# A hybrid conv and attention kernel on one core: the group statistics of its first stage in four parts, and TensorE's row sums in two calls

## The chip, the cores and the metric

The kernel runs on one core of a Trainium2 chip. The metric is device time in microseconds (us), the median of several executions. Engines are called TensorE (PE; PEld is its weight load), VectorE (DVE), ScalarE (ACT), GpSimd (POOL) and SyncE (SP, which here only issues transfers).

## The reference

The input is 16 images of 128 channels and 16 x 16 pixels. The part that matters here is the start:

```python
def _gn(v, G=32, eps=1e-05):
    B_, C_, H_, W_ = v.shape
    g = v.reshape(B_, G, C_ // G, H_, W_)
    m = jnp.mean(g, axis=(2, 3, 4), keepdims=True)
    s = jnp.var(g, axis=(2, 3, 4), keepdims=True)
    return ((g - m) / jnp.sqrt(s + eps)).reshape(v.shape)
...
x = x + _L0_conv_ref(_gn(x), L0_conv_f1)
x = x + _L1_conv_ref(_gn(x), ...)
t = _to_tokens(x)
...
```

Each group norm takes mean and variance over 4 neighbouring channels of one image. The first addition is a 3 x 3 filter, the same for every channel. The second group norm needs the image after the filter; the attention behind it (layer norm, 8 heads) works image by image. Behind it, on all tokens, come linear attention, a layer of experts, causal attention and a second layer of experts.

## The kernel before

The first attention stage (`attention_stage`, with `first` true) also holds the filter (class `Filter`). The images lie with channels on the 128 partitions. The filter works in four chunks of 4 images; the attention works in eight pairs of images. Each engine has its own program, and the engines meet by semaphores. An engine runs its program in order, so a wait holds up all that is queued behind it.

**The head.** VectorE takes the statistics of all 16 input images (`group_stats(0)`), and TensorE averages over the groups by a matmul with a block matrix (`group_means`, L318 for means, L321 for variances; the means come back to VectorE at L232, the variances at L239). ScalarE then writes the normed images (`ypad`, L299). The filter is split into a sum along rows and one along columns. Rows of chunks 0 and 2 are done by VectorE (`filter_rows`, L261 and L263), rows of chunks 1 and 3 by TensorE (`sum_rows`, L331, 12 matmul passes a chunk) with a copy by ScalarE (`copy_rows`, L289). All columns are done by VectorE (`filter_columns`, L274 and L276), which also adds the input and so makes `x1`. After its copies ScalarE clears the buffers `split` of queries and keys (L308, eight instructions); SP waits for that, sends ones into them (L164), and waits for their landing before its next transfer.

**The statistics of `x1`** come in two parts: part 1 is chunk 0 (images 0 to 3), part 2 all other images (4 to 15). Each part runs whole: a bn_stats (L226) and a bn_aggr (L229) for every image, the mean by TensorE, four small steps on VectorE (L232 to L235), the variance by TensorE, one small step (L239), and a power on GpSimd (`invert`, L105) that makes the inverse deviation. VectorE waits for TensorE twice in each part. On TensorE part 1's matmuls are queued behind the row sums of both chunks.

**The slots.** Behind the head every engine walks the same list of slots, g = -32 to 207, and each step has an offset to the first slot of its pair: pair q has 16 slots from 16q, one for each head of its two images. For pair q VectorE or GpSimd norms the two images (`norm_first_images`, L682, for pairs 0 and 1; `norm_images`, L564, later), TensorE turns them (`normed_in`, `images_in`, L1008), VectorE takes layer norm statistics (`stats_in`, L697; `aggregate`, L709 and L711), GpSimd the power (L105), and VectorE norms the tokens (`norm_in`, L720). TensorE turns them back (`channels_in`), ScalarE scales them (L890), TensorE projects (`project_q` L1048, `project_k` L1051, `project_v` L1056). ScalarE and VectorE split the products into a high and a low part (L901, `low_part` L736), and SP spreads the parts over `split` (L517). In slot g TensorE makes the scores of one head (`scores`, L1078), and VectorE their row maxima (`peaks`, L747); 14 slots later come the scores that go through the exponential (`keyed_scores`, L1098; `exp`, L915).

Part 2 of the statistics stands at g = -10 (`rest.start`) on VectorE, TensorE and GpSimd, ahead of `normed_in(1)` (g = -10), `stats_in` of pair 1 (g = -9 and -8), `norm_in` of pair 1 (g = -4 to -1) and the first scores (g = 0). TensorE also waits there for all row copies, and for part 2's variances to have left their bank. That bank is `out_bank[1]`, into which `turn_peaks` (g = 8, L1143) is the first to write after it.

## Time and profile before

| | us |
|---|---|
| runs shown: median of 3 | 922.3 |
| lowest and highest of them | 920.26, 924.35 |
| the profiled execution | 916.58 |
| its span, first to last instruction | 914.8 |
| TensorE busy | 689.2 |
| VectorE busy | 538.7 |
| ScalarE busy | 500.0 |
| GpSimd busy | 396.3 |

The profile is of one execution; its times count from its first instruction. An engine's busy time is what its instructions took; the time beside it is waiting. The granted clock of TensorE over the whole span is 0.878 of full. The stage with the change is the first one: its slot 0 begins some 70 us into the span.

### The profile page before, as it was taken

How to read it: one execution, taken by the hardware profiler on the slowest of the kernel's cores; microseconds unless marked ns; L12 is line 12 of the kernel's file. 1: busy time of each engine (PE TensorE's matmuls, PEld its weight loads, DVE VectorE, ACT ScalarE, POOL GpSimd, SP SyncE). 2: the span in 40 equal slices, each digit the busy share in tenths (PEclk: the TensorE clock that was granted, in tenths of full speed). 3: DMA queues.
4: the chain of work that ended last, by engine and by line, in shares of the span. 5: the costliest groups of instructions: out<-in, count | busy, mean ns of one | idle time of the engine just before them, and what ended most of it. 6: DMA issues, size and time to landing. Idle time of an engine off the chain costs nothing. (4 is left out here: it accounts for less than half of the span.)

```text
span 914.8 us, 19380 instructions
## 1 busy us (share of the span) xinstructions
PE 689.2 (75%) x5483; PEld 576.0 (63%) x5484; DVE 538.7 (59%) x1826; ACT 500.0 (55%) x1090; POOL 396.3 (43%) x519
## 2 busy tenths in 40 slices
PE   0647999998747778529993699999998215999963
PEld 0325677766535667419992478877787215999962
DVE  4787788887326787425553577787675221444436
ACT  2632667677625666417761155566566204788846
POOL 4045444431022556425665221155434642888860
PEclk9857999999959898759997699999999656999995
DMA  5033333343035000012213655555542131333319
GB/s 147 0 89 96 101 95 96 97 107 85 2 106 126 18 18 25 24 52 77 69 52 75 148 164 148 142 161 146 150 123 60 38 78 45 96 92 92 92 57 264
DMA packets 111944, 83.61 MB, mean 91 GB/s; under 512 B 23168, under 2 KB 106240, under 8 KB 111872
## 3 DMA queue, kind: packets, MB, share of 16 engines
q1 hardware_dynamic: 103232, 67.72, 28.3%
q0 software_dynamic: 6912, 14.22, 4.8%
q10 hardware_dynamic: 1728, 0.79, 0.4%
q8 instruction: 35, 0.57, 0.3%
q14 instruction: 37, 0.30, 0.1%
HBM read 28.61 MB, written 19.47 MB: 53 GB/s over the span
## 5 line engine op out<-in xcount | busy, mean ns | idle before, releaser
L915 ACT ACTIVATE a_probs<-a_keyed 128x512 f32<-128x512 f32 (+1 forms) x256 | 137.4, 542 | 115.4 <-PE a_keyed L1098 113.3
L2212 POOL DMA_INDIRECT m_y_rows<-m_b_y_now,m_b_answer_at x120 | 117.2, 977 | 57.8 <-issue 46.8
L1078 PE MATMUL a_score<-k_split,q_split 128*128 128x256 f32 (+1 forms) x512 | 137.3, 352 | 2.0 <-DVE a_peak L747 1.8
L2296 PE MATMUL m_b_h<-m_b_xT,m_b_w_now 128*128 128x128 f32 x960 | 130.6, 281 | 0.7 <-ACT m_b_w_now L2238 0.6
L2296 PEld LDWEIGHTS m_b_h<-m_b_xT,m_b_w_now 128*128 128x128 f32 x960 | 120.2, 197 | 1.6 <-issue 1.5
L1098 PE MATMUL a_keyed<-q_split,k_split 128*128 128x256 f32 (+1 forms) x512 | 112.1, 302 | 0.5 <-ACT a_probs L915 0.5
L1861 POOL DMA_INDIRECT m_x_rows<-m_r_rows,m_r_row_to x96 | 94.1, 981 | 41.2 <-issue 22.6
L1078 PEld LDWEIGHTS a_score<-k_split,q_split 128*128 128x128 f32 x512 | 88.1, 197 | 27.8 <-issue 17.4
L747 DVE TENSOR_REDUCE a_peak<-a_score 128x2 f32<-128x512 f32 x128 | 86.2, 685 | 20.4 <-PE a_score L1078 20.0
L747 DVE TENSOR_REDUCE a_chunk_peak<-a_score 128x3 f32<-128x384 f32 x128 | 70.7, 554 | 39.5 <-PE a_score L1078 37.2
L2304 PE MATMUL m_b_y<-m_w_down,m_b_hidT 128*128 x640 | 91.0, 276 | 0.4 <-DVE m_b_y_now L2268 0.3
L1098 PEld LDWEIGHTS a_keyed<-q_split,k_split 128*128 128x128 f32 x512 | 86.0, 193 | 2.6 <-ACT a_probs L915 1.6
L2304 PEld LDWEIGHTS m_b_y<-m_w_down,m_b_hidT 128*128 128x128 f32 x640 | 80.8, 192 | 0.8 <-issue 0.8
L2238 ACT ACTIVATE m_b_w_now<-m_w_in 128x512 f32 x120 | 75.3, 628 | 9.9 <-issue 6.4
L105 POOL TENSOR_TENSOR a_rstd<-a_moments,minus_half 128x4 f32<-128x4 f32 x24 | 25.5, 1061 | 123.4 <-DVE a_moments L711 123.3
L2252 DVE TENSOR_TENSOR m_b_hidT<-m_b_half,m_b_h 128x256 f32<-128x256 f32 x80 | 33.7, 422 | 71.6 <-ACT m_b_half L2231 70.8
L1122 PE MATMUL a_out<-a_probs,a_values 128*32 128x256 f32 (+1 forms) x1024 | 62.3, 361 | 0.5 <-ACT a_probs L915 0.5
L2288 PE MATMUL m_b_x<-ident,m_b_x_now 128*128 128x128 f32 x120 | 33.8, 282 | 34.2 <-DMA m_b_x_now<-m_x_rows 34.2
L105 POOL TENSOR_TENSOR m_r_rstd<-m_r_moments,minus_half 128x4 f32<-128x4 f32 x16 | 16.5, 1032 | 87.8 <-DVE m_r_moments L1903 87.8
L2258 DVE TENSOR_TENSOR m_b_half<-m_b_h,m_bias_up 128x512 f32<-128x512 f32 x40 | 27.7, 692 | 40.2 <-PE m_b_h L2296 40.2
L1073 PE MATMUL a_score<-mask_q,ident_bf 128*128 128x384 bf16 x128 | 43.1, 337 | 8.9 <-DMA k_split<-a_k_low 7.3
L1094 PE MATMUL a_keyed<-mask_k,ident_bf 128*128 128x384 bf16 x128 | 43.0, 336 | 0.8 <-DMA q_split<-a_peak_parts 0.8
(288 smaller groups left out, 1409.1 us busy)
## 6 DMA issues: line engine op xcount, KB each, us to landing
q_split<-a_q_high SPq DMA_DIRECT2D x64, 128.0 KB, 2.4
k_split<-a_k_high SPq DMA_DIRECT2D x64, 128.0 KB, 2.5
q_split<-a_q_low SPq DMA_DIRECT2D x64, 128.0 KB, 2.5
k_split<-a_k_low SPq DMA_DIRECT2D x64, 128.0 KB, 2.4
m_b_x_now<-m_x_rows SPq DMA_DIRECT2D x120, 64.5 KB, 1.8
m_found<-m_y_rows SPq DMA_DIRECT2D x8, 512.0 KB, 7.3
a_probs<-in_x SPq DMA_DIRECT2D x4, 512.0 KB, 5.9
m_w_in<-in_L_ffn_W SPq DMA_DIRECT2D x1, 2048.0 KB
```

Source lines behind the costliest of these rows:

```text
L747: nc.vector.tensor_reduce(to, score_bank[n % 2][:, 0:width].rearrange("p (q k) -> p q k", q=chunks), AXIS.X, ALU.max).then_inc(peaked, 1)
L915: nc.scalar.activation(probs[:, n % HEADS, 0:width], keyed_bank[n % 2][:, 0:width], ACT.Exp, scale=DH ** -0.5).then_inc(probs_ready, 1)
L1073: nc.tensor.matmul(bank[:, 0:width], keep.ident_bf[:], keep.mask_q[:], start=True, stop=False)
L1078: last = nc.tensor.matmul(bank[:, start:stop], split[0][:, buffer, h, tile * P:(tile + 1) * P], split[1][:, buffer, h, 0:keys], start=not ...
L1094: nc.tensor.matmul(bank[:, 0:width], keep.ident_bf[:], keep.mask_k[:], start=True, stop=False)
L1098: last = nc.tensor.matmul(cols, split[1][:, buffer, h, k * P:(k + 1) * P], split[0][:, buffer, h, after:PIXELS], start=not causal, stop=no ...
L1122: last = nc.tensor.matmul(out_bank[p][j * QUAD:(j + 1) * QUAD, half * PIXELS + after:(half + 1) * PIXELS], values[:, q % 2, p * IMG_TILES ...
L1861: pool.indirect_dma_start(out=self.x_rows, out_offset=bass.IndirectOffsetOnAxis(ap=self.row_to[:, k, j:j + 1], axis=0), in_=self.rows[:, k ...
L2212: pool.indirect_dma_start(out=y_rows, out_offset=bass.IndirectOffsetOnAxis(ap=answer_at[i][:], axis=0), in_=y_now[i][:], in_offset=None)\
L2238: nc.scalar.activation(w_now[i % STAGED][:], staged_source(expert, i), ACT.Copy)\
L2296: last = nc.tensor.matmul(bank_h[i % 2][:, cols], w_now[i % STAGED][:, cols], xT[i][:], start=True, stop=True)
L2304: last = nc.tensor.matmul(bank_y[i % 2][:, 0:P], hidT[i][:, j * P:(j + 1) * P], w_down[:, expert(i), j, :].rearrange("p e c -> p (e c)"), ...
```

## The change

- TensorE: `sum_rows` takes one chunk at a time. The order is now row sums of chunk 1, `group_means(1)`, row sums of chunk 3, where both row sums stood ahead of `group_means(1)`.
- The statistics have four parts: part 0 as before, part 1 images 0 to 3, part 2 images 4 to 7, part 3 images 8 to 15.
- `group_stats` is cut into `image_stats` (bn_stats and bn_aggr), `group_spread` (the four small steps behind the mean) and `group_variance` (the one behind the variance), and `group_means` into `mean_of_groups` and `variance_of_groups`.
- Part 2 on VectorE: `image_stats` at g = -10, `group_spread` at -7, `group_variance` at -5. On TensorE: mean at -8, variance at -6. On GpSimd: the power at -2.
- Part 3 on VectorE: two images in each of the slots 0 to 3, behind that slot's peaks; `group_spread` at 5, `group_variance` at 7. On TensorE: mean at 5, variance at 7, each ahead of that slot's scores. On GpSimd: the power at 8.
- TensorE's wait for the row copies moves to g = 0, and its wait for the bank (now for four parts) to g = 8, ahead of that slot's scores.

```diff
--- before.py
+++ after.py
@@ -144,7 +144,8 @@
         self.split_cleared, self.ones_here = mem.sem("split_cleared"), mem.sem("split_ones_here")
         self.link = Chain(mem, "conv_dve")
         self.of_part = [(self.mean1, self.rstd1, slice(0, IMAGES)), (keep.mean2, keep.rstd2, slice(0, CHUNK)),
-                        (keep.mean2, keep.rstd2, slice(CHUNK, IMAGES))]
+                        (keep.mean2, keep.rstd2, slice(CHUNK, 2 * CHUNK)),
+                        (keep.mean2, keep.rstd2, slice(2 * CHUNK, IMAGES))]
 
 
 
@@ -214,29 +215,43 @@
 
 
 
-    def group_stats(self, dve, part):
-        nc, link, stats, moments, gap = self.nc, self.link, self.stats, self.moments, self.gap
+    def image_stats(self, dve, part, some):
+        nc, stats, moments = self.nc, self.stats, self.moments
         source = self.keep.x1 if part else self.xin
-        mean, _, images = self.of_part[part]
-        if part == 2:
+        images = range(IMAGES)[self.of_part[part][2]]
+        if part == 2 and some[0] == images[0]:
             dve.wait_ge(self.rstd_ready, 2)
-        for i in range(IMAGES)[images]:
+        for i in some:
             if part == 0 and i % CHUNK == 0:
                 dve.wait_ge(self.x_loaded[i // CHUNK], 16)
             last = nc.vector.bn_stats(stats[:, i, :], source[:, i, :])
-        link(dve, last)
-        for i in range(IMAGES)[images]:
+        self.link(dve, last)
+        for i in some:
             last = nc.vector.bn_aggr(moments[:, i, :], stats[:, i, :])
-        last.then_inc(self.moments_ready, 1)
+        if some[-1] == images[-1]:
+            last.then_inc(self.moments_ready, 1)
+
+    def group_spread(self, dve, part):
+        nc, link, moments, gap = self.nc, self.link, self.moments, self.gap
+        mean, _, images = self.of_part[part]
         dve.wait_ge(self.mean_ready, part + 1)
         link(dve, nc.vector.tensor_copy(mean[:, images], self.bank[:, images]))
         link(dve, nc.vector.tensor_tensor(gap[:, images], moments[:, images, 0], mean[:, images], ALU.subtract))
         link(dve, nc.vector.tensor_tensor(gap[:, images], gap[:, images], gap[:, images], ALU.mult))
         nc.vector.tensor_tensor(self.spread[:, images], gap[:, images], moments[:, images, 1], ALU.add)\
             .then_inc(self.spread_ready, 1)
+
+    def group_variance(self, dve, part):
+        images = self.of_part[part][2]
         dve.wait_ge(self.var_ready, part + 1)
         variances = self.bank[:, IMAGES + images.start:IMAGES + images.stop]
-        nc.vector.tensor_scalar(self.spread[:, images], variances, GN_EPS, None, ALU.add).then_inc(self.var_copied, 1)
+        self.nc.vector.tensor_scalar(self.spread[:, images], variances, GN_EPS, None, ALU.add)\
+            .then_inc(self.var_copied, 1)
+
+    def group_stats(self, dve, part):
+        self.image_stats(dve, part, range(IMAGES)[self.of_part[part][2]])
+        self.group_spread(dve, part)
+        self.group_variance(dve, part)
 
     def set_taps(self, dve):
         nc, link, taps, ftaps, tap_sum = self.nc, self.link, self.taps, self.ftaps, self.tap_sum
@@ -312,26 +327,32 @@
 
 
 
+    def mean_of_groups(self, pe, part):
+        images = self.of_part[part][2]
+        pe.wait_ge(self.moments_ready, part + 1)
+        self.nc.tensor.matmul(self.bank[:, images], self.group[:], self.moments[:, images, 0], start=True, stop=True)\
+            .then_inc(self.mean_ready, 1)
+
+    def variance_of_groups(self, pe, part):
+        images = self.of_part[part][2]
+        pe.wait_ge(self.spread_ready, part + 1)
+        self.nc.tensor.matmul(self.bank[:, IMAGES + images.start:IMAGES + images.stop], self.group[:],
+                              self.spread[:, images], start=True, stop=True).then_inc(self.var_ready, 1)
+
     def group_means(self, pe, part):
-        nc, bank, images = self.nc, self.bank, self.of_part[part][2]
-        pe.wait_ge(self.moments_ready, part + 1)
-        nc.tensor.matmul(bank[:, images], self.group[:], self.moments[:, images, 0], start=True, stop=True)\
-            .then_inc(self.mean_ready, 1)
-        pe.wait_ge(self.spread_ready, part + 1)
-        nc.tensor.matmul(bank[:, IMAGES + images.start:IMAGES + images.stop], self.group[:], self.spread[:, images],
-                         start=True, stop=True).then_inc(self.var_ready, 1)
-
-    def sum_rows(self, pe):
-        nc = self.nc
+        self.mean_of_groups(pe, part)
+        self.variance_of_groups(pe, part)
+
+    def sum_rows(self, pe, n):
+        nc, c = self.nc, ROWS_BY_PE[n]
         pe.wait_ge(self.diagonals_ready, 1)
-        for n, c in enumerate(ROWS_BY_PE):
-            pe.wait_ge(self.y_ready, c + 1)
-            for i in range(2):
-                for k in range(3):
-                    last = nc.tensor.matmul(self.row_banks[2 * n + i][:], self.diagonals[:, k, :],
-                                            self.ypad[c][:, 2 * i:2 * i + 2, :, k:k + SIDE],
-                                            start=k == 0, stop=k == 2)
-            last.then_inc(self.rows_summed, 1)
+        pe.wait_ge(self.y_ready, c + 1)
+        for i in range(2):
+            for k in range(3):
+                last = nc.tensor.matmul(self.row_banks[2 * n + i][:], self.diagonals[:, k, :],
+                                        self.ypad[c][:, 2 * i:2 * i + 2, :, k:k + SIDE],
+                                        start=k == 0, stop=k == 2)
+        last.then_inc(self.rows_summed, 1)
 
 
 class AttentionWeights:
@@ -483,7 +504,6 @@
             return image // RING + (0 if first else 1)
 
         slots = range(-32, SLOTS + 80)
-        ahead, rest = (range(-32, -10), range(-10, slots.stop)) if first else (range(0), slots)
 
         def place_of(n):
 
@@ -612,8 +632,10 @@
                     nc.gpsimd.tensor_tensor(bias_sum[:], bias_o[:], weights.beta[:], ALU.add).then_inc(bias_summed, 1)
                     filtered.invert(pool, 1)
                 for g in slots:
-                    if first and g == rest.start:
+                    if first and g == -2:
                         filtered.invert(pool, 2)
+                    if first and g == 8:
+                        filtered.invert(pool, 3)
                     if first:
                         for q in due(g, 39):
                             invert(1, q)
@@ -802,14 +824,24 @@
                         filtered.filter_columns(dve, 2)
                     if first and g == -16:
                         filtered.filter_columns(dve, 3)
-                    if first and g == rest.start:
-                        filtered.group_stats(dve, 2)
+                    if first and g == -10:
+                        filtered.image_stats(dve, 2, range(CHUNK, 2 * CHUNK))
+                    if first and g == -7:
+                        filtered.group_spread(dve, 2)
+                    if first and g == -5:
+                        filtered.group_variance(dve, 2)
                     for q in due(g, 9):
                         low_peak(q, 0)
                     for q in due(g, 17):
                         low_peak(q, 1)
                     if 0 <= g < SLOTS:
                         peaks(g)
+                    if first and 0 <= g < CHUNK:
+                        filtered.image_stats(dve, 3, range(2 * (g + CHUNK), 2 * (g + CHUNK) + 2))
+                    if first and g == 5:
+                        filtered.group_spread(dve, 3)
+                    if first and g == 7:
+                        filtered.group_variance(dve, 3)
                     if causal:
                         for q in due(g, 7):
                             join_peaks(q, 0)
@@ -1177,16 +1209,25 @@
                 if first:
                     pe.wait_ge(filtered.group_ready, 1)
                     filtered.group_means(pe, 0)
-                    filtered.sum_rows(pe)
+                    filtered.sum_rows(pe, 0)
                     filtered.group_means(pe, 1)
+                    filtered.sum_rows(pe, 1)
                     normed_in(0)
                     images_in(0)
                 pe.wait_ge(w_ready, 1)
                 for g in slots:
-                    if first and g == rest.start:
-                        filtered.group_means(pe, 2)
+                    if first and g == -8:
+                        filtered.mean_of_groups(pe, 2)
+                    if first and g == -6:
+                        filtered.variance_of_groups(pe, 2)
+                    if first and g == 0:
                         pe.wait_ge(filtered.rows_copied, len(ROWS_BY_PE))
-                        pe.wait_ge(filtered.var_copied, 3)
+                    if first and g == 5:
+                        filtered.mean_of_groups(pe, 3)
+                    if first and g == 7:
+                        filtered.variance_of_groups(pe, 3)
+                    if first and g == 8:
+                        pe.wait_ge(filtered.var_copied, 4)
                     if 0 <= g < SLOTS:
                         scores(g)
                     if 0 <= g - LEAD < SLOTS:
```

## Rows read from the trace of the kernel before

**Rows 1.** The page, part 1: busy us, share of the span and instructions of each engine.
```profile
PE 689.2 (75%) x5483; PEld 576.0 (63%) x5484; DVE 538.7 (59%) x1826; ACT 500.0 (55%) x1090; POOL 396.3 (43%) x519
```

**Rows 2.** Timeline, 0 to 45 us: start, us, engine, line, op, out<-in, count, idle before.
```profile
29.49 5.31 PE L331 MATMUL a_keyed<-ypad,diagonals 128*128 128x512 f32 x12
...
34.64 0.28 PE L318 MATMUL a_out<-gn_moments,group 128*128 128x4 f32 x2
...
34.84 1.08 ACT L289 ACTIVATE hpad<-a_keyed 128x512 f32<-128x512 f32 x2 [4.07 <-PE a_keyed L331]
34.96 0.16 DVE L232 COPY mean<-a_out 128x4 f32<-128x4 f32 x1 [5.06 <-PE a_out L318]
...
35.77 0.38 PE L321 MATMUL a_out<-gn_spread,group 128*128 128x4 f32 x2 [0.85 <-DVE gn_spread L235]
35.81 7.31 ACT L308 ACTIVATE q_split<-zero_row 128x2048 fp32r<-128x2048 f32 x4
```

**Rows 3.** Timeline, 45 to 75 us, up to VectorE's k_low.
```profile
50.34 2.83 SPq L164 DMA_DIRECT2D k_split<-ones  x4
...
52.22 1.28 DVE L274 SCALAR_TENSOR_TENSOR x<-hpad,ftaps,a_probs 128x1024 f32<-128x1024 f32 x1
...
53.54 2.18 DVE L274 SCALAR_TENSOR_TENSOR x<-hpad,ftaps,x 128x1024 f32<-128x1024 f32 x1
53.58 0.78 ACT L890 ACTIVATE a_xnT<-a_in,a_norms 128x512 f32<-128x512 f32 x1 [2.78 <-PE a_in L1008]
...
54.41 2.07 PE L1048 MATMUL a_in<-a_xnT,a_wq 128*128 128x512 f32 x2 [0.87 <-ACT a_xnT L890]
...
57.30 1.24 SPq L517 DMA_DIRECT2D q_split<-a_q_high  x2
...
58.95 0.75 DVE L736 SCALAR_TENSOR_TENSOR a_k_low<-a_in,a_bias_qk,a_k_high 128x512 fp32r<-128x512 f32 x1 [0.24 <-ACT a_k_high L901]
```

**Rows 4.** The same view, from there to the last norm_in of pair 1.
```profile
59.61 4.01 DVE L226 BATCH_NORM_STATS2 gn_stats<-x 128x6 f32<-128x256 f32 x12
...
63.66 0.90 DVE L229 BATCH_NORM_AGGREGATE gn_moments<-gn_stats 128x2 f32<-128x6 f32 x12
...
66.98 2.28 POOL L105 TENSOR_TENSOR rstd<-gn_spread,minus_half 128x12 f32<-128x12 f32 x1 [7.94 <-DVE gn_spread L239]
...
68.13 0.89 DVE L697 BATCH_NORM_STATS2 a_stats<-a_in 128x6 f32<-128x128 f32 x4 [1.23 <-PE a_in L1008]
...
69.05 0.38 DVE L709 BATCH_NORM_AGGREGATE a_moments<-a_stats 128x2 f32<-128x6 f32 x4
...
69.71 1.01 POOL L105 TENSOR_TENSOR a_rstd<-a_moments,minus_half 128x4 f32<-128x4 f32 x1 [0.45 <-DVE a_moments L711]
...
70.76 1.37 DVE L720 TENSOR_SCALAR a_xh<-a_in,a_moments,a_rstd 128x128 f32<-128x128 f32 x4 [1.12 <-POOL a_rstd L105]
```

**Rows 5.** Timeline, 66 to 100 us: VectorE's peaks of slots 0 to 7, and two others.
```profile
72.04 0.68 DVE L747 TENSOR_REDUCE a_peak<-a_score 128x2 f32<-128x512 f32 x1
...
73.76 1.29 DVE L747 TENSOR_REDUCE a_peak<-a_score 128x2 f32<-128x512 f32 x2 [1.04 <-PE a_score L1078]
...
76.24 2.44 POOL L564 TENSOR_SCALAR a_x_norm<-x,mean,rstd 128x256 f32<-128x256 f32 x2
...
76.70 1.29 DVE L747 TENSOR_REDUCE a_peak<-a_score 128x2 f32<-128x512 f32 x2 [1.65 <-PE a_score L1078]
...
80.13 1.51 DVE L747 TENSOR_REDUCE a_peak<-a_score 128x2 f32<-128x512 f32 x2 [0.23 <-PE a_score L1078]
...
80.44 1.01 PE L1078 MATMUL a_score<-k_split,q_split 128*128 128x256 f32 x4
```

**Rows 6.** Engines busy in two stretches; third number from the end: TensorE's granted clock.
```profile
40.00:42.00 2.00, 1.52 (x7) 1.52 (x8) 2.00 (x7) 2.00 (x2) 0.00 (x0) 0.50 0.00 0
...
76.00:78.00 2.00, 2.00 (x9) 1.49 (x7) 1.30 (x3) 0.69 (x1) 1.99 (x3) 0.74 0.00 0
```

**Rows 7.** The page, part 6: DMA issues, KB each, us to landing.
```profile
k_split<-a_k_low SPq DMA_DIRECT2D x64, 128.0 KB, 2.4
```

## The prediction

> **What bounds the kernel now.** I read the page's busy shares first: TensorE 75%, VectorE 59% of 914.8 us [rows 1]. No engine is full, so what a change is worth depends on which wait ends last in the stretch that it touches. The chain that ended last reaches back only through the final expert stage, so for this edit I read the timeline of the first 90 us, engine by engine.
>
> In the head VectorE stands still for 5.06 us, because the mean of images 0 to 3 (L318) is queued on TensorE behind both batches of row sums (L331). The second batch takes 5.31 us from 29.49, though the moments were there 5.06 us before 34.96, at 29.90 [rows 2]. ScalarE then copies that batch (L289) and clears eight buffers (L308), one long run from 34.84 to 50.3 [rows 2, 3].
>
> In the feed of the first scores VectorE finishes k_low at 59.7, does twelve bn_stats (4.01 us) and twelve bn_aggr (0.90), and makes two round trips to TensorE. Only then does TensorE turn pair 1 (its product reaches VectorE at 68.13), so that pair 1's norm_in ends at 72.04 [rows 3, 4]. Slot 0's peak is behind it.
>
> In slots 0 to 7 VectorE is not full: it stands 1.04, 1.65 and 0.23 us [rows 5]. TensorE's granted clock there is 0.50 of full (1.2 of 2.4 GHz) until it rises within 76 to 78 us [rows 6].
>
> The profiled execution took 916.6 us, 5.7 below the median of the runs shown (922.3). The sum is made against 916.6 and its difference is carried to the median. About 0.5%, 4.6 us, is what a measurement of this kernel can tell from no change.
>
> **Step 1, the means ahead of the second row sums.** The mean's matmuls start at about 30.0 (0.28 us), VectorE's copy at 30.3 instead of 34.96: VectorE is 4.65 us earlier. Four small steps (34.96 to 35.77, 0.8 us) and the variance matmuls (0.38) follow, so the second row sums start at 31.5 instead of 29.49, 2.0 us later [rows 2]. Everything of ScalarE queued behind them moves by 2.0: both copies, the eight clears, and SP's transfer of ones, which waits for the clears (50.34 to 52.35) [rows 2, 3]. ScalarE had 2.78 us idle before L890; the delay uses 2.0 of it. So L890 starts at 52.8 instead of 53.58 and project_q at 53.6 instead of 54.41: **0.8 us gained out of 4.65**, because ScalarE is late next and VectorE waits for it ahead of low_part. The ones are not the limit: four issues take 2.83 us, and with a landing of about 2 us, estimated from the 2.4 of the k_low transfers [rows 7], they are down near 57, beside the 56.5 at which q_high is ready [rows 3]. If they land later, SP's spread starts at 57.3 as now. K_low's landing is then between 64 and 65.2 (four pairs of issues of 1.24 to 1.3 each, then 2.4) [rows 3, 7], and norm_in, below, is later either way.
>
> filter_columns(3) now runs from 47.6, with slack to 56.5, and its worst row (2.18 us beside GpSimd's add) fits three times [rows 3]. filter_rows, place_weights and the other filters only move with VectorE.
>
> **Step 2, four images instead of twelve before slot 0.** VectorE's k_low moves 0.8 earlier, to 58.17, and the next starts at 58.83. From there the path is: four bn_stats 1.41 (59.61's group of twelve is 0.34 each, the last a little longer), four bn_aggr and the link 0.4, together 1.8 [rows 4]. TensorE goes from project_v straight to normed_in(1) and no longer waits for the group means, so pair 1's product is there at about 60.7 (53.6, three projections of 2 us [rows 3], a turn of half that). Then two pairs of bn_stats 0.9 to 1.0, group_spread 0.8 (four steps of 0.2, as in [rows 2]), aggregate 0.66 up to GpSimd's start, the power 1.0, norm_in 1.3 [rows 4]. The sum is 6.6, so norm_in ends at 65.4 instead of 72.04: **6.6 us earlier**, with step 1's 0.8 in it. The variance's matmul and group_variance lie beside GpSimd's power. The first scores are possible from k_low's landing, at most 65.2, and so are not later than this.
>
> **Step 3, the other eight images inside slots 0 to 7.** Eight bn_stats (2.8), eight bn_aggr (0.6 to 0.8) and four links make 0.95 us in each of slots 0 to 3; group_spread (0.8) comes in slot 5 and group_variance (0.2) in slot 7: **4.8 us more for VectorE** in this stretch. The bounds: if it all fills idle time, 2.9 of 4.8 vanish and 1.9 come back; if it lies wholly on the path, 4.8. I walked the slots with the durations of [rows 5], 0.65 a peak and 0.75 a low part. Peak 0 is at 65.4, peak 1 at 67.1 (waiting for TensorE), peaks 2 and 3 at 68.7 and 70.3, peak 4 at 71.9. Then low_part, peak 5 at 73.3, group_spread to 74.7, low_part, peak 6 at 75.45. TensorE turns pair 2's images only after that low_part, then runs the variance and scores(7), so peak 7 ends at 77.7, 3.9 before its 81.64. group_variance adds 0.2, and scores(8) now waits for it (about 0.5, two heads' matmuls being 1.01 [rows 5]), where before it ran ahead. Slot 8's peak is **3.3 us earlier** than now: 3.3 of the 6.6 were given back. I take this value, nearer to the middle of its bounds (1.9 and 4.8), since the first idle is filled and the later ones are replaced by new waits on TensorE.
>
> **What is hidden.** TensorE's four extra small matmuls (0.28 to 0.38 a pair) fall where it waits for VectorE. Part 3's power on eight columns lies between 1.0 (four columns) and 2.28 (twelve) [rows 4]. It comes at slot 8, and GpSimd's next power is due two slots later, so its cover is about two slots; without it, it would delay norm_in of pair 2 by up to 1 us. SP issues nothing new. From slot 8 on, VectorE has the same work as now, and the shift should stay to the end of the stage and of the kernel.
>
> **A rule weighed.** The row shows a filter step of VectorE at 2.18 us beside a GpSimd add, against 1.28 for the same form just before it (52.22) [rows 3]. GpSimd's norm_images(2) takes 2.44 us for two [rows 5] and by my walk ends near 72.7, a microsecond before group_spread at 73.9. The Trainium skill, SBUF — State Buffer, section "Who interferes with whom", says that a VectorE instruction with two SBUF inputs and a GpSimd instruction reading SBUF exclude each other for the whole instruction, while one with a single input is free. By that rule bn_stats costs nothing extra there, but a step of group_spread that met norm_images would wait for up to one half of its 2.44, and the sum would be -2.1 instead of -3.3.
>
> The sum: -0.8 - 5.8 + 3.3 = **-3.3**; 916.6 becomes 913.3, the median 919.0.
>
> **Rivals.**
> - *All hidden.* TensorE's clock rises earlier (project_q to normed_in now follow without a gap) and the 4.8 us fill idle time. Then at least -6.6 + 1.9 = -4.7 and at most -6.6. For it: VectorE's 2.9 us of idle [rows 5]. Against: these lie in slots 1 to 6, group_spread not. I take -5.6: 916.7.
> - *TensorE becomes the bound of slots 4 to 8.* Its clock stays at 0.50, since VectorE's inserts leave it gaps. Then project_k, project_v, the turns and the extra matmuls cost about 2 us more before slot 8 (project_q's two passes are 2.07 us at 0.50 [rows 3]). -3.3 + 2.0 = -1.3: 921.0. Against: it did rise here, within 76 to 78 [rows 6].
> - *The second row sums run at half clock, and the kernel is slower.* The new pause on TensorE (0.3 and 0.8 us around the small matmuls) lets the clock fall as it had fallen by 40 to 42 us, after TensorE stood from 36.2 [rows 2, 6]. The twelve passes then take 10.6 instead of 5.3. ScalarE, bound from there on, hands all of it down: -3.3 + 5.3 = +2.0, 924.3. It decides from the eighth slow pass (0.44 each, 3.3 / 0.44 = 7.5). Against: the pause is far shorter than that idle.
> - *It does nothing*: the first means come no earlier, or slot 8's new wait takes all: 922.3.
>
> **How the numbers follow.** Forecast 0.50; all hidden 0.20; TensorE bound 0.17; half clock 0.09; nothing 0.04. The range reaches from the far end of all hidden (922.3 - 6.6 = 915.7) to half clock (924.3). Faster by over 0.5% means below 917.7: most of all hidden (0.18) and the forecast's edge (0.07), 0.25. Slower by over 0.5% (926.9) is no case of its own; several mishaps together, 0.05. The rest, 0.70, is no change that can be told.
>
> **What would show it.** Right: VectorE's L232 for images 0 to 3 near 30.3; ScalarE's L890 near 52.8 with no idle before it but VectorE idle some 4 us before L736; norm_in of pair 1 ending near 65.4; VectorE nearly full in slots 0 to 7; slot 8's peak near 78.6. Wrong: second row sums longer than 6 us, peak 8 before 77 or after 80, or an equal shift at slot 8 that is gone by the end of the stage.

## The result, and the profile after

The changed kernel took 913.42 us (median of five runs, 911.48 to 916.26) against 922.3: ratio 0.9909, interval 0.9882 to 0.9936. That is 8.9 us, or 0.9%, faster. It lies below the range (915.7 to 924.3), and "faster by over 0.5%" had been given 0.25.

The two profiled executions don't show these 8.9 us: 916.26 us for the changed kernel (span 914.5), the longest of its five runs, and 916.58 for the one before (span 914.8), shorter than any of its runs above. Read row against row they end 0.3 us apart. So the page alone would have said "no change"; what follows reads first where the shift arises and then where this pair loses it.

The head, in the timeline of the changed kernel (start, us, engine, line, op, out<-in, count, idle before and its releaser):

```profile
22.66 8.02 PE L352 MATMUL a_score<-ypad,diagonals 128*128 128x512 f32 x12 [7.74 <-ACT ypad L314]
...
30.84 0.16 DVE L238 COPY mean<-a_out 128x4 f32<-128x4 f32 x1 [0.97 <-PE a_out L333]
...
31.89 5.40 PE L352 MATMUL a_keyed<-ypad,diagonals 128*128 128x512 f32 x12
...
37.32 1.08 ACT L304 ACTIVATE hpad<-a_keyed 128x512 f32<-128x512 f32 x2 [5.52 <-PE a_keyed L352]
...
48.33 2.18 POOL L603 TENSOR_TENSOR a_residual<-a_xh,a_gamma 128x512 f32<-128x512 f32 x1 [3.32 <-DVE a_xh L742]
...
49.41 2.18 DVE L289 SCALAR_TENSOR_TENSOR x<-hpad,ftaps,x 128x1024 f32<-128x1024 f32 x1
51.63 1.28 DVE L291 SCALAR_TENSOR_TENSOR x<-hpad,ftaps,x 128x1024 f32<-128x1024 f32 x1
...
53.17 0.78 ACT L922 ACTIVATE a_xnT<-a_in,a_norms 128x512 f32<-128x512 f32 x1
...
54.00 2.07 PE L1080 MATMUL a_in<-a_xnT,a_wq 128*128 128x512 f32 x2 [4.59 <-ACT a_xnT L922]
...
56.91 0.75 DVE L758 SCALAR_TENSOR_TENSOR a_q_low<-a_in,a_bias_qk,a_q_high 128x512 fp32r<-128x512 f32 x1 [3.99 <-ACT a_q_high L933]
57.32 1.24 SPq L537 DMA_DIRECT2D q_split<-a_q_high  x2
...
58.54 0.75 DVE L758 SCALAR_TENSOR_TENSOR a_k_low<-a_in,a_bias_qk,a_k_high 128x512 fp32r<-128x512 f32 x1 [0.89 <-ACT a_k_high L933]
```

VectorE has its means at 30.84 instead of 34.96 [rows 2], with 0.97 us of idle where 5.06 stood. The second row sums take 5.40 us, against 5.31 before. ScalarE's copy comes 2.48 us later than in [rows 2], its L922 has no idle left before it (2.78 in [rows 3]), and VectorE then waits 3.99 us for ScalarE ahead of q_low. Of 4.12 us won at the means, k_low keeps 0.41.

The feed of the first scores and slots 0 to 8 of the same timeline:

```profile
59.21 1.39 DVE L227 BATCH_NORM_STATS2 gn_stats<-x 128x6 f32<-128x256 f32 x4
...
64.08 1.37 DVE L742 TENSOR_SCALAR a_xh<-a_in,a_moments,a_rstd 128x128 f32<-128x128 f32 x4 [0.99 <-POOL a_rstd L105]
...
64.37 0.47 PE L1110 MATMUL a_score<-k_split,q_split 128*128 128x256 f32 x2 [1.48 <-DMA k_split<-a_k_low]
...
65.37 0.68 DVE L769 TENSOR_REDUCE a_peak<-a_score 128x2 f32<-128x512 f32 x1
...
65.97 0.74 DVE L227 BATCH_NORM_STATS2 gn_stats<-x 128x6 f32<-128x256 f32 x2
...
66.22 1.30 POOL L603 TENSOR_TENSOR a_residual<-a_xh,a_gamma 128x512 f32<-128x512 f32 x1
...
70.27 2.45 POOL L584 TENSOR_SCALAR a_x_norm<-x,mean,rstd 128x256 f32<-128x256 f32 x2
...
73.50 0.16 DVE L238 COPY mean<-a_out 128x8 f32<-128x8 f32 x1
...
76.22 0.69 DVE L769 TENSOR_REDUCE a_peak<-a_score 128x2 f32<-128x512 f32 x1 [0.67 <-PE a_score L1110]
...
77.04 0.51 PE L1110 MATMUL a_score<-k_split,q_split 128*128 128x256 f32 x2 [0.85 <-DVE gn_spread L248]
...
77.07 1.67 POOL L105 TENSOR_TENSOR rstd<-gn_spread,minus_half 128x8 f32<-128x8 f32 x1 [4.35 <-DVE gn_spread L248]
...
77.59 0.69 DVE L769 TENSOR_REDUCE a_peak<-a_score 128x2 f32<-128x512 f32 x1 [0.19 <-PE a_score L1110]
...
78.60 0.26 DVE L782 SCALAR_TENSOR_TENSOR a_peak_parts<-a_out,a_peak_parts 16x128 fp32r<-16x128 f32 x1
```

Slot 8's peak and the first low_peak in the timeline of the kernel before:

```profile
81.97 0.67 DVE L747 TENSOR_REDUCE a_peak<-a_score 128x2 f32<-128x512 f32 x1
...
82.96 0.26 DVE L760 SCALAR_TENSOR_TENSOR a_peak_parts<-a_out,a_peak_parts 16x128 fp32r<-16x128 f32 x1
```

norm_in of pair 1 ends at 65.45 (72.13 in [rows 4]). Slot 7's peak ends at 76.91 where [rows 5] end at 81.64, slot 8's starts at 77.59 instead of 81.97, and the first low_peak (the last row) is at 78.60, 4.36 us earlier than the 82.96 of the kernel before. The new wait of scores(8) for group_variance is there (0.85), and the power on eight columns (1.67) ends at 78.7, ahead of the next at 80.03.

How full the slots are, by windows of 8 and 6 us, changed kernel (busy us and instructions of PE, PEld, DVE, ACT, POOL; then TensorE's granted clock, DMA share, GB/s):

```profile
69.00:77.00 8.00, 4.92 (x29) 3.35 (x27) 7.15 (x22) 1.97 (x3) 3.71 (x3) 1.00 0.38 100
77.00:83.00 6.00, 4.23 (x22) 2.99 (x23) 5.77 (x19) 1.15 (x3) 3.92 (x3) 0.96 0.30 77
```

VectorE is busy 7.15 of 8 us, and TensorE's clock is already full; in the kernel before it rose within 76 to 78 us [rows 6]. From here the first attention stage carries the shift: its last low_peak is 4.5 us earlier. Behind it the linear stage gives 3.2 us back and the rest of the kernel 1.0.

### Four executions of each kernel, by stage

Repeated profiles of both kernels show where this comes from. Each stretch is measured between starts of rows: head, to the first low_peak; first stage, to the last low_peak of the first attention; linear, to the last addition of the linear stage's output on VectorE (l_bank_y); rest, to the end of the span.

```
profile                    head   first stage  linear   rest   span
before (that of the rows)  82.96    152.97     141.86   537.0  914.8
before, e4_before_b        82.84    153.04     141.84   537.0  914.7
before, e1_before_again    83.48    153.46     145.65   537.6  920.2
before, e4_before_c        83.98    153.52     145.99   536.9  920.4
changed (that above)       78.60    152.85     145.05   538.0  914.5
changed, e1_after_again    78.03    152.37     142.93   536.0  909.3
changed, e4_after_b        78.09    152.68     141.96   539.4  912.1
changed, e4_after_c        78.08    152.34     142.88   537.8  911.1
```

The marks in the timelines of e4_before_c, of the changed kernel's first profile and of e4_after_c:

```profile
83.98 0.26 DVE L760 SCALAR_TENSOR_TENSOR a_peak_parts<-a_out,a_peak_parts 16x128 fp32r<-16x128 f32 x1
...
237.50 0.28 DVE L760 SCALAR_TENSOR_TENSOR a_peak_parts<-a_out,a_peak_parts 16x128 fp32r<-16x128 f32 x1 [1.64 <-ACT a_peak_parts L906]
...
383.49 0.69 DVE L1419 TENSOR_TENSOR t<-t,l_bank_y 128x512 f32<-128x512 f32 x1 [2.82 <-PE l_bank_y L1623]
```

```profile
231.45 0.28 DVE L782 SCALAR_TENSOR_TENSOR a_peak_parts<-a_out,a_peak_parts 16x128 fp32r<-16x128 f32 x1 [1.64 <-ACT a_peak_parts L938]
...
376.50 0.69 DVE L1460 TENSOR_TENSOR t<-t,l_bank_y 128x512 f32<-128x512 f32 x1 [0.96 <-PE l_bank_y L1664]
```

```profile
230.42 0.28 DVE L782 SCALAR_TENSOR_TENSOR a_peak_parts<-a_out,a_peak_parts 16x128 fp32r<-16x128 f32 x1 [1.63 <-ACT a_peak_parts L938]
...
373.30 0.69 DVE L1460 TENSOR_TENSOR t<-t,l_bank_y 128x512 f32<-128x512 f32 x1 [1.88 <-PE l_bank_y L1664]
```

The four profiles of the kernel before are of two kinds: linear stretch 141.8 to 141.9 and span 914.8, or 145.7 to 146.0 and span 920.3. The profile on which the prediction rests is of the short kind, and short runs are rare: of 148 further runs of this kernel, 32 took under 918.5 us. The changed kernel's first profile has the longest linear stretch of its four, so that pair sets the best of one against the worst of the other. The linear stretch goes with TensorE's granted clock: over the whole stretch it is 0.84 in the seven profiles, of all runs of this document, in which the stretch takes 141.5 to 142.9 us, and 0.81 to 0.83 in the thirteen with 143.4 to 146.4. No run sets that clock apart from all else, so this is an agreement and not yet a cause. Windows of 300 to 372 us, first of the profile before that the rows are from, then of the first profile after:

```profile
300.00:372.00 72.00, 56.53 (x348) 46.53 (x347) 54.54 (x259) 45.96 (x108) 43.03 (x44) 0.87 0.06 20
```

```profile
300.00:372.00 72.00, 57.21 (x342) 48.01 (x343) 51.27 (x244) 43.08 (x102) 41.81 (x42) 0.84 0.06 21
```

The head's length, in turn, begins ahead of anything that was changed, with TensorE's first row sums. In the timelines of the kernel before (first profile) and of e4_before_c:

```profile
22.70 6.96 PE L331 MATMUL a_score<-ypad,diagonals 128*128 128x512 f32 x12 [7.74 <-ACT ypad L299]
```

```profile
22.82 7.84 PE L331 MATMUL a_score<-ypad,diagonals 128*128 128x512 f32 x12 [7.74 <-ACT ypad L299]
```

In the order of the table they take 6.96, 7.01, 7.63 and 7.84 us, and project_q follows them: 54.41, 54.28, 55.03, 55.41. Two runs whose edit lies behind the head (e3_before_late1 and e3_before_late2, below) have 8.32 and 8.37, and their first low_peak is at 84.77 and 84.69. In the changed kernel the same row sums take 8.02, 7.28, 7.67 and 7.19 us, and project_q starts at 54.00, 53.45, 53.51 and 53.57: it follows less, because the means also wait for VectorE's moments. So the first pair sets nearly the shortest head of the one kernel against the longest of the other. With like row sums the first low_peak is 4.9 us earlier (6.96 and 7.19) or 5.4 (7.63 and 7.67), where that pair shows 4.4.

With the kernel before weighted one short execution to four long ones (the 32 of 148), the differences are: head 83.6 to 78.2, -5.4; first stage -0.8; linear 145.0 to 143.2, -1.8; rest +0.6; together -7.4. Over all runs, 153 of before and 19 of the changed kernel, the means are 920.6 and 913.5: **-7.1 us**. The weights are an estimate, from four profiles each, and the runs' times have more groups than these two. The -5.4 of the head is larger than its scatter; the -1.8 of the linear stretch is not, as the two kernels' values there overlap.

### The profile page after: what moved, and what is told of

The parts are those of the page before. It is cut to its first block and busy times, and to the rows that moved or that the text cites. A ratio compares the mean times of both kernels' runs of the same rounds, so it can differ in the third digit from the quotient of the medians.

```text
span 914.5 us, 19395 instructions
## 1 busy us (share of the span) xinstructions
PE 693.9 (76%) x5487; PEld 579.1 (63%) x5488; DVE 538.2 (59%) x1831; ACT 500.3 (55%) x1090; POOL 396.0 (43%) x520
```

## The experiments

The letters of the theories are explained in the quoted texts. Every ratio is to the kernel before on the same chip (921.2 to 923.6 us, and 920.25 for the last four). Extra instructions write to unused or overwritten places and leave nothing out.

**Repeats.** Both kernels again, unchanged.

> The kernel before, unchanged, against itself: what two medians of one program differ by, and how far the stages behind the first one lie apart in two profiles of one program. Theory A: the ratio is within 0.3% of 1, the first stage's slots within 0.1 us of the first profile, the later stages up to 4 us apart through TensorE's clock. Rival B: the later stages agree too.

> The changed kernel again, beside the kernel before on the same chip. Theory A (the change moves the first attention stage 4.5 us earlier, as slot by slot in the two traces, and nothing behind it; the rest of the measured 8.9 is TensorE's clock in later stages, which falls differently in different executions): about -4.5 us, ratio 0.995, and in the profile the slots of the first stage 4.5 us earlier again, with the stages behind it apart by some other number than the 0.3 of the first pair of profiles. Rival B (the whole 8.9 belongs to the change): ratio 0.990 to 0.992 again.

> The kernel before, one more profile: how long its head (up to the first low_peak, behind slot 9) and its linear attention stage last in another execution. Theory G (in the kernel before TensorE's clock rises for good in slots 1 to 7 only at 77 to 80 us by the execution, and slot 9 comes at 83.0 to 84.8 with it; the profile that the forecast was made against had the earliest rise): rise between 77 and 80, low_peak between 83.0 and 84.8. Rival A (the head is the same in every execution): 83.0 to 83.5.

> The same again. Theory G: as for the run beside it, with a rise and a low_peak of its own; over all profiles of this kernel the low_peak comes at 84.2 on average.

> The changed kernel, one more profile. Theory G: the clock rises for good at 68.5 to 71.5 us, low_peak at 77.8 to 78.8, on average 5.5 to 6 us ahead of the kernel before and not 4.4; the linear attention stage between 142 and 146.5 us. Rival A: 78.0 to 78.6, and 4.4 to 5 ahead.

> The changed kernel once more, with the same expectations as the run beside it: theory G a low_peak at 77.8 to 78.8, rival A at 78.0 to 78.6.

Before: 920.72 (0.9988, 0.9964 to 1.0012), 920.95 (1.0009, 0.9987 to 1.0032) and 920.04 (0.9994, 0.9959 to 1.0029). Changed: 912.86 (0.9928, 0.9903 to 0.9953), 914.24 (0.9935, 0.9889 to 0.9981) and 912.68 (0.9916, 0.9887 to 0.9944). The gain repeats on each chip, and the table above is from these profiles. The last four were made to see whether before's head is usually later than in its first profile. It is, by 0.5 to 1.0 us in the long kind: part of the missing gain, not all of it. Theory A of e1_before_again (the first stage within 0.1 us) is thereby refuted; e1_after_again's 0.9928 lies between its theory A (0.995) and its rival B (0.990 to 0.992), and its interval excludes neither.

**One part alone.** In e1_sums, and again in e5_sums_b, only TensorE's order of row sums and means is changed; in e1_parts only the statistics.

```diff
# e1_sums, e5_sums_b, from before (sum_rows takes one chunk)
                     filtered.group_means(pe, 0)
-                    filtered.sum_rows(pe)
+                    filtered.sum_rows(pe, 0)
                     filtered.group_means(pe, 1)
+                    filtered.sum_rows(pe, 1)
# e1_parts: the whole change, with these lines back in before's order
-                    filtered.sum_rows(pe, 0)
-                    filtered.group_means(pe, 1)
-                    filtered.sum_rows(pe, 1)
+                    filtered.sum_rows(pe, 0)
+                    filtered.sum_rows(pe, 1)
+                    filtered.group_means(pe, 1)
```

> Only the first part of the change: the first images' means between the two row sums; the group statistics in two parts as before. Theory A: VectorE's mean step comes about 4.1 us earlier, but ScalarE's copy and clears come 2.4 later, so project_q starts only 0.4 us earlier and slot 8's peak 0.4 earlier; time -0.4 us, same. Rival C (VectorE's 5 us wait was on the path): -4 us.

> Only the order of the row sums and the first means, once more, since its runs came 3.6 us below before on average where the walk gives 0.4. Theory G (the order moves project_q by 0.4 us, and beyond that changes only when TensorE's clock rises): project_q 0.3 to 0.7 us earlier than in before, rise for good at 76.5 to 78.5, low_peak at 83 to 83.6, that is about 1 us ahead of before's average; the rest of the 3.6 in the later stages or not there again. Rival C (the order alone is worth 3 to 4 us in the head): low_peak at 81 or earlier.

> Only the second part: images 4 to 7 before the first scores and 8 to 15 in slots 0 to 7, with both row sums ahead of the first images' means as before. Theory A: project_q stays at 54.4, norm_in of pair 1 ends 6.2 us earlier, slot 8's peak 4.0 earlier: time -4.0 us. Rival C: the larger part of the gain is the other half's, and this one gives -1 or less, since its work comes back in the slots.

Sums alone: 916.03 (0.9964, 0.9941 to 0.9986) and, on another chip, 918.28 (0.9952, 0.9933 to 0.997). Parts alone: 914.26 (0.9922, 0.99 to 0.9944). In the timeline of e1_sums the means come early, but project_q no earlier than in the first profile of before:

```profile
31.38 0.16 DVE L232 COPY mean<-a_out 128x4 f32<-128x4 f32 x1 [1.37 <-PE a_out L318]
...
54.55 2.08 PE L1047 MATMUL a_in<-a_xnT,a_wq 128*128 128x512 f32 x2 [4.60 <-ACT a_xnT L889]
...
83.10 0.26 DVE L759 SCALAR_TENSOR_TENSOR a_peak_parts<-a_out,a_peak_parts 16x128 fp32r<-16x128 f32 x1
```

Its first row sums are long, 8.42 us; the profiles of before with 8.32 and 8.37 have project_q at 55.84 and 55.72. Its first low_peak is at 83.10, where those two have 84.77 and 84.69; that of e5_sums_b, with row sums of 7.19, is at 82.45, against 82.96 for 6.96. So step 1 alone moves the head by about 0.5 to 1.6 us, and yet the runs are 5 us shorter in the median, 3.6 to 4.2 in the mean. Those of e1_sums fall into two groups, seven at 914.4 to 916.2 and five at 919.4 to 919.9. In e1_parts the means stay late and the statistics alone bring the slots forward:

```profile
34.87 0.16 DVE L238 COPY mean<-a_out 128x4 f32<-128x4 f32 x1 [5.17 <-PE a_out L333]
...
64.82 1.37 DVE L742 TENSOR_SCALAR a_xh<-a_in,a_moments,a_rstd 128x128 f32<-128x128 f32 x4 [0.79 <-POOL a_rstd L105]
...
78.31 0.69 DVE L769 TENSOR_REDUCE a_peak<-a_score 128x2 f32<-128x512 f32 x1 [0.19 <-PE a_score L1110]
```

Slot 8's peak is at 78.31, 0.7 behind the first profile of the whole change and 1.2 behind e4_after_c (77.06), whose first row sums are as short (7.19, here 7.06). Steps 2 and 3 together bring about three quarters of the head's gain. The medians of the two parts (-5 and -7) add to more than the whole change's -8: what they give past the head doesn't simply add up.

**Delay in the head.** Extra bn_stats of VectorE ahead of the first means, into a spare tile: 3 and 8 in the kernel before, 13 in the changed one, which sets its slots back to before's place.

```diff
+        if part == 0:
+            for k in range(3):      # 8, 13
+                last = nc.vector.bn_stats(self.spare[:, k, :], source[:, k, :])
```

> The kernel before with three more bn_stats of VectorE (1.06 us by 0.353 each) in the head's first statistics, written to a spare tile that nobody reads: all that follows starts about 1.1 us later, and nothing else is changed. Theory A (a shift of the first stage passes on as it is, and the later stages scatter about the same mean): +1.1 us, ratio 1.001. Rival D (where TensorE's clock falls in the later stages hangs on when the stage before ends): the time moves by something else than 1.1, by 2 us or more either way, with the granted clock of 240 to 400 us changed.

> The same with eight more bn_stats (2.8 us). Theory A: +2.8 us, ratio 1.003. Rival D: off that by 2 us or more.

> The changed kernel with thirteen more bn_stats (4.6 us), so that its slots from 8 on stand where those of the kernel before stand. Theory A: 4.6 us above the changed kernel, so within 1 us of before once the later stages' luck is averaged; if the changed kernel keeps 3 to 4 us over before even so, they come from another thing than the shift (rival D, or the clock in the first stage itself).

Before with 3: 921.85 (0.9999, 0.9979 to 1.0019); with 8: 922.14 (1.0022, 1.0 to 1.0045); changed with 13: 916.64 (0.9958, 0.9941 to 0.9975). Their first low_peak is at 85.67, 87.30 and 82.41, and by their means the three take 0.3, 2.1 and 3.5 us more than the kernels that they start from. Against the profiles of before with like first row sums (84.77 and 84.69) the first two low_peaks are 0.9 and 2.6 us late, so the inserted 1.06 and 2.8 reach them nearly whole; to the end they go through in part, within this scatter. But with 13 the first low_peak is only 1.1 us ahead of e1_before_again (first row sums of 7.52 and 7.63), the end of the first stage 2.0, and the runs are still 3.6 us shorter in the mean (2.3 to 5.4 by the interval). Its profile has a linear stretch of 142.7. So part of the gain lies behind the first low_peak; how much of it lies behind the first stage too, one profile can't show, and what brings it was not found.

**Delay behind the head.** The next theory was that the later stages' time depends on when they begin. TensorE repeats the k projection of pair 6, late in the first stage: once and twice in before, three times in the changed kernel.

```diff
                 def project_k(q):
+                    for _ in range(1 if first and q == 6 else 0):      # 2, 3
+                        nc.tensor.matmul(in_bank[0][:], wk[:], xnT[:], start=True, stop=True)
```

> The kernel before with pair 6's k projection written once more (the same values, two passes, about 1.0 us of TensorE) at slot 84, where TensorE's clock has long been at its full level: wasted work in the middle of the first stage. Theory F (the linear attention stage, from the first stage's end to its last token update, lasts 141.5 to 143 us or 145 to 146.4 by where TensorE's clock falls in it, and that hangs on when the stage starts against the clock's changes in the head): the stage starts 1 us later and most of its runs move from the long to the short form: time -2 to -3 us. Rival A (later stages scatter without regard to it): +1 us, ratio 1.001.

> The same with the projection written twice more (about 2.0 us). Theory F: a different mixture of long and short forms than at +0 and +1; the time is off +2 by 2 us or more, or back at the long form. Rival A: +2 us.

> The changed kernel with three more writings (about 3 us). Theory F: its linear stage, mostly of the short form, becomes mostly long: +5 to +6.5 us over the changed kernel. Rival A: +3 us over the changed kernel.

Once: 919.42 (0.9983, 0.9965 to 1.0001); twice: 922.39 (1.0002, 0.9981 to 1.0024); three times in the changed kernel: 916.85 (0.9962, 0.9942 to 0.9981), 3.4 to 4 above it. The first leans the way this theory expected, but its interval holds no change; the last is nearer to a plain delay of 3. The theory isn't borne out, nor excluded.

**ScalarE late next.** ScalarE's eight clears go ahead of the copy of the second row sums, into the 5.52 us in which it stands; in e5_clears_weights ScalarE also places the weights, before 15 us, which VectorE did.

```diff
         copy_rows(0)
-        copy_rows(1)
         act.wait_ge(self.step, 4)
...
         last.then_inc(self.split_cleared, 1)
+        copy_rows(1)
```

> The changed kernel, with ScalarE clearing its eight buffers ahead of the copy of the second row sums instead of behind it: ScalarE no longer waits 5.5 us for TensorE. Theory A (in the head ScalarE is late, and VectorE's 4 us before low_part wait for it): project_q at about 50.4 instead of 54.0, VectorE's idle before low_part gone, its low parts some 3 us earlier, slot 8's peak 3 us earlier and the time 3 us below the changed kernel. Rival E (the ones' transfer, or the second row sums, is late instead): no change within 1 us.

> The changed kernel with the clears first and, besides, the four copies of the weights made by ScalarE ahead of its first normed image, where it is idle, instead of by VectorE (0.9 us) between the filter's steps. Expected if VectorE is now late in the head: another 0.6 to 0.9 us before project_q and the low parts, time 0.5 to 1 us below the clears alone (909.3). Rival (the weights land later than ScalarE's idle time ends at 18.3): ypad and all behind it late by as much, slower than the clears alone.

The timeline of e2_clears_first:

```profile
45.94 1.08 ACT L304 ACTIVATE hpad<-a_keyed 128x512 f32<-128x512 f32 x2
...
49.27 2.19 DVE L289 SCALAR_TENSOR_TENSOR x<-hpad,ftaps,x 128x1024 f32<-128x1024 f32 x1
...
50.15 2.07 PE L1080 MATMUL a_in<-a_xnT,a_wq 128*128 128x512 f32 x2 [0.87 <-ACT a_xnT L922]
50.53 2.06 POOL L606 TENSOR_TENSOR t<-t,a_residual 128x512 f32<-128x512 f32 x1
...
53.71 0.75 DVE L758 SCALAR_TENSOR_TENSOR a_q_low<-a_in,a_bias_qk,a_q_high 128x512 fp32r<-128x512 f32 x1
...
75.16 0.26 DVE L782 SCALAR_TENSOR_TENSOR a_peak_parts<-a_out,a_peak_parts 16x128 fp32r<-16x128 f32 x1
```

project_q starts at 50.15 instead of 54.00, q_low has no idle before it, and the first low_peak comes 3.4 us earlier than in the changed kernel. **909.32 us (0.9884, 0.9859 to 0.9909): faster than before, and by its ratio than the changed kernel**, which ran on other chips; five of its six runs (the sixth took 912.57) lie below every run of the changed kernel, whose shortest took 911.06. The wait that ate step 1 was ScalarE's clears. With the weights moved too, the first low_peak is 0.55 us earlier still, but the time is 914.48 (0.9912, 0.9885 to 0.9939) on a chip where before took 923.6; its profile has a linear stretch of 145.5. Whether that edit gains anything is left open.

**What the inserts cost.** The statistics of images 4 to 11 go into VectorE's 4 us of idle ahead of q_low, and only images 12 to 15 into slots 0 and 1.

```diff
-                    if first and g == -10:
+                    if first and g == -13:
                         filtered.image_stats(dve, 2, range(CHUNK, 2 * CHUNK))
+                        filtered.image_stats(dve, 3, range(2 * CHUNK, 3 * CHUNK))
...
-                    if first and 0 <= g < CHUNK:
-                        filtered.image_stats(dve, 3, range(2 * (g + CHUNK), 2 * (g + CHUNK) + 2))
+                    if first and 0 <= g < 2:
+                        filtered.image_stats(dve, 3, range(3 * CHUNK + 2 * g, 3 * CHUNK + 2 * g + 2))
```

> The changed kernel with the bn_stats and bn_aggr of images 4 to 11 ahead of VectorE's low parts (where it waits 4.0 us for ScalarE's q_high) and those of images 12 to 15 in slots 0 and 1. It measures what the work costs at its places in the change. By the two traces: four images' 1.8 us leave the path before norm_in of pair 1, of which TensorE's normed_in keeps about 0.9; two slots' inserts (1.9 us) leave the slots: slot 8's peak 1.5 to 2.7 us earlier than in the changed kernel, time -1.5 to -2.7. Rival (the slots are bound by TensorE anyway): slot 8's peak at most 1 us earlier.

In its timeline, and behind it in that of e4_after_c:

```profile
62.65 1.36 DVE L742 TENSOR_SCALAR a_xh<-a_in,a_moments,a_rstd 128x128 f32<-128x128 f32 x4 [0.99 <-POOL a_rstd L105]
...
64.66 0.69 DVE L769 TENSOR_REDUCE a_peak<-a_score 128x2 f32<-128x512 f32 x1 [0.65 <-PE a_score L1111]
...
74.99 0.69 DVE L769 TENSOR_REDUCE a_peak<-a_score 128x2 f32<-128x512 f32 x1 [0.19 <-PE a_score L1111]
```

```profile
64.89 0.69 DVE L769 TENSOR_REDUCE a_peak<-a_score 128x2 f32<-128x512 f32 x1
...
77.06 0.69 DVE L769 TENSOR_REDUCE a_peak<-a_score 128x2 f32<-128x512 f32 x1 [0.19 <-PE a_score L1110]
```

The first row sums are alike here (7.15 and 7.19 us), so these two can be compared. norm_in ends at 64.01, 0.9 us earlier; slot 0's peak starts only 0.2 earlier, since it now waits 0.65 us for TensorE; slot 8's starts 2.1 earlier. So the inserts of slots 2 and 3, about 1 us each, cost 1.8 between slot 0 and slot 8, nearly their whole length. The time is 911.96 (0.9895, 0.9866 to 0.9924), about 1 us below the changed kernel's, too little to tell from it.

## Why the prediction was wrong

**Carrying the sum to the median: this step failed.** The prediction set 916.6 against the median 922.3 and carried -3.3 over, as if the 5.7 between them were common to both kernels. They are not. They are what before's common executions have and its profiled one has not: by the table 4 us in the linear stretch, some 0.8 in the head (its first row sums) and 0.5 in the first stage. Of the changed kernel's four profiles three have a linear stretch of 142.0 to 142.9 us, and the first row sums reach its head only in part. "The shift should stay to the end of the stage and of the kernel" held for the stage (4.4 to 4.5 us throughout, in this pair) and failed for the kernel: in this pair it shrinks to 0.3, and in the means it grows to 7.1. Of these the head has about 5.4. What decides the linear stretch's length was not found. Neither the head's shift (after plus 13, sums alone) nor a later delay was shown to explain it, and the first row sums alone don't: 7.06 us go with a stretch of 146.4 in e1_parts, 7.91 with 141.5 in e2_clears_first.

**The give-back of step 3 was mis-sized.** 3.3 of 6.6 us were to be given back in slots 0 to 8; 2.3 were (65.45 for norm_in is 6.7 early, slot 8's peak 4.4 early). The walk holds to 0.25 us up to slot 4's peak (71.67 for 71.9). From there to slot 8's peak it counted 6.7 us, and 5.9 passed: slot 7's peak ends at 76.91 instead of the walk's 77.7, slot 8's starts at 77.59 instead of 78.6. TensorE is at full clock there. "All hidden" had named a clock that rises earlier as the reason. For slots 0 to 3 this isn't so: the clock rises at 69 us in this profile and between 70.5 and 71.5 in the other three, and from slot 0's peak to slot 8's it is 12.17 to 12.22 us in all four. What half clock would cost in slots 4 to 7, no run shows. The -4.4 is between the forecast and that rival's nearest bound (-4.7). Had -4.4 been the sum, the same carrying would have given 917.9, still too long by 4.5.

**Step 1: right in kind; in size by the execution.** ScalarE is late next, by the rows and by e2_clears_first. In the first pair the means came at 30.84, not 30.3, because the first row sums took 8.02 us instead of 6.96 and the matmul stands behind them, and k_low gained 0.41 instead of 0.8. In the other three profiles of the changed kernel the means came at 30.28 to 30.41 and project_q at 53.45 to 53.57, as forecast (30.3 and 53.6). The sum had taken the first row sums as equal in both executions without saying so.

**Step 2: right at its end, partly by luck.** norm_in of pair 1 was forecast to end at 65.4 and ended at 65.45, with 0.4 less from step 1 and 0.4 more from its own terms; in the other three profiles it ended at 64.88 to 64.95. The scores came at 64.37, released by k_low's landing, inside the forecast's 64 to 65.2. e1_parts shows that this step, with what step 3 gives back, carries most of the head's gain.

**Hidden work: right.** Part 3's power took 1.67 us, inside 1.0 to 2.28, and delayed nothing. SP's spread still starts at 57.32, the later of the two cases that the prediction allowed.

**The rule of the skill.** A VectorE step beside GpSimd's add again took 2.18 us, the next one, with GpSimd idle, 1.28. The two bn_stats at 65.97 ran beside GpSimd's add at 66.22 in 0.74, as did those at 67.69 with the adds still going; the first two at 59.61 in the kernel before, with GpSimd idle, also took 0.74. The Trainium skill, SBUF — State Buffer, section "Who interferes with whom", on two-input and single-input instructions, agrees with both. Its price fell away here because norm_images(2) ended at 72.72 and group_spread began at 73.50: they didn't meet.

**The rivals.** Half clock: no, the second row sums took 5.40 us. TensorE the bound: no, its clock was full from slot 4 on, and the stretch was shorter than the walk and not longer. Nothing: no. "All hidden" was near in the head (4.4 us in the first pair, 4.9 to 5.4 with like row sums, for its 4.7 to 6.6), though not by the clock in slots 0 to 3, and its 916.7 fails by the same carrying. The range ended at that rival's far end, 915.7; no case held that the later stages could take part in the gain.

## What to carry to other kernels

When the profiled execution stands well off the median, find out first which stretch holds the difference, by profiles of several executions: a sum made on an uncommon execution can't be carried over as it stands. When a wait goes away, look at what the engine that is late next does just before; here moving ScalarE's clears into its own idle time was worth another 0.4%. And work put into a stretch in which its engine waits need not cost its length: here VectorE's 4.8 us in slots 0 to 7 cost 2.3, though those of slots 2 and 3, where it no longer waits, cost nearly all of theirs. Last, compare two executions only where what lies ahead of the edit took the same time in both.

## What had not been expected of the hardware

The same program on the same chip took from 914.5 to 923.2 us, 1% apart, and the long executions differ from the short ones mostly in the linear stage, which keeps TensorE busy for 63 to 79% of the time (40.6 of the 64 us from 236, 56.5 of the 72 from 300, in the profile before). The Trainium skill, TensorE: Matmul & The Clock Gate, Part 1, says that one kernel has more or fewer matmuls at the low clock from run to run. The trace agrees: the first row sums of the kernel before take 6.96 to 7.84 us in its four profiles, their weight loads begin 0.85 us apart at first and 0.43 later, and the later pace sets in at 26.06 us in the shortest and at 27.92 in the longest (the view gives the granted clock as 1.00 all through there, so this is read from the pace).

GpSimd pays for VectorE's two-input steps too: its two adds at L606 and L608, of the same form, took 1.26 and 1.27 us in the changed kernel, where VectorE stood, and 2.06 and 2.13 in e2_clears_first beside its filter steps.
